# GpSimd's drains moved: two into the gated groups, three instead of three in the expert steps

## What was changed

GpSimd now drains after gated groups 9 and 15 and after expert steps 5, 10 and 14, where it drained after expert steps 9, 12 and 15. Nothing else changes: the same 64 and 71 scatters are issued in the same order.

```diff
-        RETIRE = (9, 12, 15)
+        RETIRE_GATE, RETIRE = (9, 15), (5, 10, 14)
...
             for s in range(3, GROUPS + 3):
                 gate_step(s)
+                if s - 3 in RETIRE_GATE:
+                    nc.gpsimd.drain()
             for s in range(1, SGROUPS + 1):
                 step(s)
                 if s in RETIRE:
                     nc.gpsimd.drain()
```

## The computation

```python
x = x + gnn(layernorm(x), adj)      # 64 graphs of 128 nodes, 128 features
                                    # 3 layers: aggregate over adj, then a GRU cell
xn = layernorm(x)                   # 8192 tokens
H = gelu(xn @ W1 + b1)              # 128 -> 512
probs = softmax(H @ Wg + bg)        # 8 experts
assign = argmax(probs)
y[t] = probs[t, assign[t]] * (H[t] @ Wd[assign[t]] + bd[assign[t]])
x = x + y
```

## Baseline

| | |
|---|---|
| median of 3 runs | 504.43 us (504.29 to 505.19) |
| profiled execution, its own time | 507.8 us |
| its span | 506.1 us |
| PE busy | 484.1 us (96%) |
| GpSimd (POOL) busy | 377.1 us (75%) |
| DVE busy | 368.1 us (73%) |
| ACT busy | 334.8 us (66%) |
| GpSimd scatters of gated rows | 64, mean 966 ns, 61.8 us busy |
| GpSimd scatters of results | 71, mean 995 ns, 70.7 us busy |

### Its profile

One profiled execution on the slowest core, in us unless ns is written; L12 is line 12 of the kernel. 1 busy time (PEld: TensorE's weight loads), 2 busy tenths in 40 slices (PEclk: granted clock), 3 DMA queues, 4 the chain that ended last, 5 costly groups with the idle time before them and its releaser, 6 DMA issues.

```text
span 506.1 us, 10433 instructions
## 1 busy us (share of the span) xinstructions
PE 484.1 (96%) x3249; PEld 403.9 (80%) x3249; DVE 368.1 (73%) x1154; ACT 334.8 (66%) x594; POOL 377.1 (75%) x373
## 2 busy tenths in 40 slices
PE   8899999999999999999999999998999999999991
PEld 4678888888888888888888867776778999998981
DVE  4758768789787897888977897778777475554541
ACT  4677796677977769966788689886664444554420
POOL 2569997779988899988877567777777766627656
PEclk9989999999999999999999999999999999999996
DMA  8878000000000000000000001112542443322110
GB/s 215 240 215 268 11 1 0 1 1 1 1 1 1 1 1 2 0 3 0 1 0 1 1 3 33 56 55 71 124 100 82 112 109 85 79 60 58 40 38 23
DMA packets 37317, 26.50 MB, mean 52 GB/s; under 512 B 6140, under 2 KB 33920, under 8 KB 37264
## 3 DMA queue, kind: packets, MB, share of 16 engines
q1 hardware_dynamic: 31344, 16.91, 13.1%
q0 software_dynamic: 4320, 8.53, 4.9%
q10 hardware_dynamic: 1600, 0.40, 0.4%
HBM read 16.69 MB, written 9.59 MB: 52 GB/s over the span
## 4 chain that ended last, share of the span: by engine, by line
PE 82%; DVE 7%; issue 4%; POOL 3%; ACT 2%; DMA 1%; POOLq 1%; DVEq 0%; ACTq 0%
PE bank L481 19%; PE bank L483 18%; PE bank L482 18%; PE bank L712 10%; PE bank L518 4%; PE bank L504 4%; PE bank L517 4%; PE bank L650 2%; POOL out_dram L459 2%; PE bank L698 1%; PE bank L607 1%; PE bank L567 1%; ACT adj_i L907 1%; DMA xrow<-in_x_dram 1%; DVE xn L999 1%
## 5 line engine op out<-in xcount | busy, mean ns | idle before, releaser
L907 ACT ACTIVATE adj_i<-bank,b1c 128x512 f32<-128x512 f32 (+1 forms) x136 | 91.0, 684 | 76.6 <-PE bank L483 75.9
L459 POOL DMA_INDIRECT out_dram<-cand,home x71 | 70.7, 995 | 44.6 <-issue 23.7
L369 POOL TENSOR_TENSOR diff<-hT,n_sb 128x512 f32<-128x512 f32 x48 | 76.5, 1593 | 11.4 <-ACT n_sb L814 11.4
L448 POOL DMA_INDIRECT sorted_rows<-xrow,pos x64 | 61.8, 966 | 20.5 <-issue 18.6
L712 PE MATMUL bank<-wd_sb,adj_i 128*128 x568 | 67.3, 276 | 1.0 <-issue 0.8
L712 PEld LDWEIGHTS bank<-wd_sb,adj_i 128*128 128x128 f32 x568 | 65.3, 192 | 1.7 <-issue 1.7
L371 POOL TENSOR_TENSOR diff<-z_sb,diff 128x512 f32<-128x512 f32 x48 | 63.4, 1321 | 3.8
L481 PE MATMUL bank<-ag_hi,wf_hi 128*128 128x512 f32 x144 | 61.1, 425 | 0.2 <-DVE ag_lo L1064 0.2
L481 PE MATMUL bank<-hT_hi,whh_hi 128*128 128x512 f32 x144 | 59.6, 414 | 0.6 <-issue 0.6
L481 PE MATMUL bank<-hT_hi,w_hi 128*128 128x512 f32 (+1 forms) x136 | 58.4, 430 | 1.8 <-ACT adj_i L907 0.7
L483 PE MATMUL bank<-hT_hi,whh_lo 128*128 128x512 f32 x144 | 58.0, 403 | 0.0
(11 more groups left out here) (176 smaller groups left out, 1115.0 us busy)
## 6 DMA issues: line engine op xcount, KB each, us to landing
adj_i<-sorted_rows SPq DMA_DIRECT2D x71, 66.0 KB
xrow<-in_x_dram SPq DMA_DIRECT2D x16, 256.0 KB, 3.8
adj_i<-in_adj_dram SPq DMA_DIRECT2D x16, 256.0 KB, 4.2
out_dram<-cand,home POOLq DMA_INDIRECT x71
sorted_rows<-xrow,pos POOLq DMA_INDIRECT x64, 2.4
sorted_rows<-padrow SPq DMA_DIRECT2D x9, 66.0 KB
bd_bc<-in_L_ffn_bd_dram SPq DMA_DIRECT2D x1, 512.0 KB, 4.1
w1raw<-in_L_ffn_W_dram SPq DMA_DIRECT2D x1, 256.0 KB, 4.4
```

Of the source, the lines that this page charges most:

```text
L369: nc.gpsimd.tensor_tensor(diff[:, b, :], hT[:, g, :], n_sb[:, b, :], ALU.subtract).then_inc(diff_ok, 1)
L448: nc.gpsimd.indirect_dma_start(out=sorted_rows, out_offset=bass.IndirectOffsetOnAxis(ap=pos[:, g, j:j + 1], axis=0), in_=xrow[:, g * GR + ...
L459: nc.gpsimd.indirect_dma_start(out=h_out, out_offset=bass.IndirectOffsetOnAxis(ap=home[:, s - 1, j:j + 1], axis=0), in_=yo[:, b, j, :], in ...
L907: nc.scalar.activation(HT[:, hb, k, 0:n], HB[k][:, 0:n], ACT.Gelu, bias=b1c[:, k:k + 1]).then_inc(done, 1)
```

## Measured

Slower: a run takes 0.78% more time than it did.

The kernel with the moved drains takes 509.83 us (median of 14 runs, 508.35 to 511.3), the kernel before in the same sessions 505.3 us (14 runs, 504.18 to 508.29): ratio 1.0078, 95% interval 1.0058 to 1.0099, so 3.9 us slower (2.9 to 5.0). The quotient of the two medians would be 1.0090, or 4.5 us; the text goes by the ratio with its interval. The profiled execution spans 508.6 us, against 506.1 us. The traces are single executions, and that of the kernel before was one of its longer ones (507.8 us, where its median is 505.3), so the ends of two traces should be compared with care.

What follows compares the result with a forecast made beforehand. The prediction took PE to bound the expert stage, at 6.8 us per step, until about 470 us and GpSimd after that. Its terms, -4.3 + 6.9 = +2.6 us, gave 507.0 us, range 502.0 to 510.0.

Steps and rivals of the forecast that it cites:

- gain of 4.3 us in the tail: Last expert steps: the drain after step 15 goes and GpSimd ends near 500, about 4.3 us earlier.
- loss of 6.9 us at the first expert steps: First expert steps: both gate drains delay scatters, DVE's step 3 and then PE, by about 6.5 to 8 us; 6.9 used.
- the sign: Whole kernel: slower, by 2.6 us; chances 0.60 slower, 0.10 within 0.2%, 0.30 faster.
- the mechanism: First expert steps: gate drains push GpSimd's scatters back 8.9 us, DVE's step 3 runs 10.4 us late, PE follows late.
- The line drawn through three old drains: GpSimd drains: 2.4 us plus 0.065 per scatter not yet drained; 5.0 us for gated group 9, 3.9 for group 15.
- PE's clock: PE at the first expert steps: the prediction has no term for a changed clock.
- PE's tolerance: Expert steps: PE forgives 3.9 us of DVE lateness, as 4.4 us cost it 0.53 us in the old trace.
- The later drains: Expert steps 5 and 10: drains absorbed, as GpSimd catches up 1.7 us per step.
- The other side: Gated groups: a drain costs only 2.4 us, push 4.8, PE loses under 3, about 502.4 us; chance of faster 0.30.

## Review

### Why the prediction was right

The prediction said 507.0 us, 2.6 us slower than 504.43, as a gain of 4.3 us in the tail less a loss of 6.9 us at the first expert steps. The change measured 3.9 us slower (ratio 1.0078), so the sign and the mechanism held. That the size came so near was in part luck, as two misjudged terms offset each other.

**The main cause.** The two drains in the gated groups push GpSimd's expert scatters back. DVE may write a result buffer again only when the scatters out of it have landed. Step 1's scatters started at 396.13 us instead of 389.25, so DVE could not write step 3's results into the same buffer until 404.72 instead of 397.00; its next split of the rows, which PE's W1 products need, stood behind that wait in program order and reached PE 5.33 us late, and PE came back at half clock. This put PE back by 7.6 us. Removing the second gate drain alone took 5.1 us off the time and cut PE's stop to 1.40 us. Giving the results four buffers in place of two, with every drain kept and GpSimd just as late (395.99 us), took the stop away entirely and turned 3.9 us slower into 3.2 us faster.

**The gain in the tail was there.** It was put at 4.3 us. With the drains in the expert steps moved and none in the gate the kernel was 3.6 us faster (ratio 0.9928, interval 0.9905 to 0.9952). Before, GpSimd entered the last steps behind PE, with its drain after step 15 still to come. With the moved drains GpSimd had caught up: it waited 1.68 us for DVE's result at 470.41 us, where no drain stands. The prediction put the gain down to the drain after step 15 and had GpSimd as the limit from about 470 us; the trace of the kernel before has it as the limit from the drain after step 9 on (8.9 us, up to 451.92), as GpSimd waited for DVE only once behind it, for 0.98 us. So the move of this long drain to step 5 (7.6 us), where time was left to catch up, belongs to the gain; how much each of the two moves gave was not isolated.

**The loss was put at 6.9 us, picked from an estimated 6.5 to 8, and was 7.6 us.** PE's Wd products that should have come 6.82 us apart came 14.46 us apart. The two parts add up: the measured -3.6 and the 7.6 from the trace make +4.0, against +3.9 measured for the whole.

**Two of the terms inside the loss were mis-sized, and they offset each other.** The line drawn through three old drains (2.4 us plus 0.065 us per scatter) was too steep for the gate: it gave 5.0 and 3.9 us, 8.9 in all, and the two drains took 3.9 and 3.3 us, 7.2 in all (idle times of 4.21 and 3.60 us less the usual 0.30 us); the scatters came 6.9 us later instead of 8.9. So the stop of PE was 5.33 us, not 6.5 to 8. The other term was PE's clock, which the prediction put at nothing: after 5.33 us of idling PE's granted clock was 0.50 from 408 to 412 us (1.2 GHz), and the W1 products there took 5.11 us instead of 2.81 us, 2.3 us more. The sum is 5.3 + 2.3 = 7.6. The Trainium skill ("TensorE: Matmul & The Clock Gate", section "What's actually happening") states just these two levels, the lower after idling; the trace agrees, with 0.50 after the long stop and 1.00 after a stop of 1.40 us.

**PE's tolerance was read rightly.** The prediction took from one place in the kernel before that PE forgives a DVE lateness of 3.9 us. The prediction counted from the time at which DVE's step was due; the traces give the same from the end of PE's Wd products. Without the second gate drain DVE's step 3 ran at 399.43 us, 5.4 us after these had ended at 393.99 us, and PE stopped for 1.40 us; with both it ran 9.4 us after them (404.72 against 395.34) and PE stopped for 5.33 us; with both and the old expert drains 8.7 us (403.77 against 395.05) and 4.67 us. All three leave 4.0 to 4.1 us.

**The later drains were absorbed.** The drains after steps 5 and 10 took 3.6 us and at most 2.7 us, and PE kept 6.8 us per step through both. Even a drain of 7.6 us after step 5, in the kernel without gate drains, did not hold PE up.

**The other side.** The prediction's strongest case against itself was a gate drain of 2.4 us, whatever the number of scatters: the scatters pushed back by 4.8 us, and 502.4 us in all. The drains took 3.9 us (40 scatters) and 3.3 us (24), and the push of 6.9 us lay midway between these 4.8 us and the 8.9 of the forecast. The distance was small: with the second gate drain, 3.3 us of GpSimd's time, left out the kernel was 1.2 us faster than the kernel before.

**The parts don't simply add with the old expert drains.** The gate drains with the old drains after steps 9, 12 and 15 kept gave 4.9 us slower, though PE lost 7.6 us at its stop there as well. A part of that has a place in the traces: the drain after step 9 was 4.9 us long, with 36 scatters since the last one, instead of 8.9 us with 100, and the hold-up of PE near 463 us (0.53 us) was gone. GpSimd, which entered the tail behind PE before, here waited 1.97 us for DVE at 486.14 us, so part of PE's loss fell into time in which GpSimd had been the limit; how the rest divides was not isolated.

### What to carry to other kernels

Price a stall on a helper engine by following its buffers: find who waits for its transfers to land, what that engine still has to do for the bounding engine behind that wait, and how late that may be. In this kernel a lateness below that (4.0 us) was free, above it each microsecond cost one, and after the two long stops the fallen clock came on top. The stalls cost most where their engine already had a backlog (GpSimd at the first expert steps) and least where it had caught up and its last work was still far off. More buffers behind it are the other way out: with four instead of two the same five drains went from a loss of 3.9 us to a gain of 3.2 us, while the buffers alone, with the old drains, gave nothing beyond the noise (ratio 0.9991).

### What the runs showed of the hardware

A drain on GpSimd grows with the scatters issued since the one before, but not along one line. Idle time less 0.30 us:

| scatters since the last drain | drain, us | where |
|---|---|---|
| 100 | 8.9, 8.9 | step 9, kernel before, and with four buffers |
| 84 | 7.6 | step 5, no gate drains |
| 44 | 4.3 | step 5, one gate drain |
| 40 | 3.9 | gated group 9 |
| 36 | 4.9 | step 9, both gate drains |
| 24 | 3.1 to 3.3 | gated group 15, three traces |
| 20 | 3.6 | step 5, full change |
| 20 | 2.7 | steps 5 and 10, five drains and four buffers |
| 12 | 2.3 to 3.9 | steps 12 and 15, old places |

Some of the values are upper bounds, as a result of DVE may have come last. Splitting one drain in several cost more in all: 7.6 us for one with 84 scatters against 3.9 + 3.3 + 3.6 = 10.8 us for three with 40, 24 and 20. The spread at 20 scatters (2.7 to 3.6 us) and at 12 (2.3 to 3.9 us) shows that something else counts too, perhaps how long the last scatter still takes to land; that was not tested.

The landing time is no constant either: from the end of step 1's last scatter to DVE's release it was 2.8 us before (394.20 to 397.00) and 3.7 us after (400.99 to 404.72); without the second gate drain it was 3.1 us (396.37 to 399.43). On this the Trainium skill ("DMA: Bandwidth & Descriptors", section "Anatomy of one DMA — SWDGE (gpsimd) path") puts a fixed cost of about 2.0 us on such a transfer, most of it the receipt that the last byte has been written; the measured values lie above it, and here they decide.
